# Q and K products of an attention kernel with both parts of y side by side

**Profiler page.** How to read it: one execution, slowest core, us unless ns; L and a number is a source line. 1 busy time by engine, 2 the same in 40 slices (tenths; PEclk the granted TensorE clock), 3 DMA queues, 4 the chain that set the end, 5 groups by cost and what they waited for, 6 DMA issues and landing times. The chain is left out here.

```text
span 2285.7 us, 53588 instructions
## 1 busy us (share of the span) xinstructions
PE 2238.9 (98%) x20966; PEld 2001.7 (88%) x20966; DVE 1353.1 (59%) x2072; ACT 403.5 (18%) x699; POOL 971.9 (43%) x606
## 2 busy tenths in 40 slices
PE   6999999999999999999999989999999999999999
PEld 5999999999989899999999868888888888888887
DVE  4456566665656575656566666555555655555554
ACT  3111101111111111111111222222222222222221
POOL 1553434343434344343434454444444444444442
PEclk8999999999999999999999999999999999999999
DMA  6321212121222212121212267777777777777773
GB/s 205 129 90 61 87 56 87 66 85 67 81 72 71 81 65 87 61 89 55 95 57 74 73 173 210 198 207 206 190 201 197 192 197 196 198 191 193 207 198 123
DMA packets 183771, 295.37 MB, mean 129 GB/s; under 512 B 30693, under 2 KB 113637, under 8 KB 183525
## 3 DMA queue, kind: packets, MB, share of 16 engines
q1 hardware_dynamic: 183596, 292.62, 43.6%
HBM read 172.74 MB, written 119.80 MB: 128 GB/s over the span
## 5 line engine op out<-in xcount | busy, mean ns | idle before, releaser
L1323 PE MATMUL qkv_ps<-y_lo,wqk_hi 128*128 128x256 f32 x2048 | 575.4, 281 | 10.7 <-issue 10.7
L1323 PE MATMUL qkv_ps<-y_hi,wqk_hi 128*128 128x256 f32 x2048 | 579.3, 283 | 0.4 <-POOL y_lo L623 0.4
L1323 PE MATMUL qkv_ps<-y_hi,wqk_lo 128*128 128x256 f32 x2048 | 575.2, 281 | 0.0
L1323 PEld LDWEIGHTS qkv_ps<-y_hi,wqk_lo 128*128 128x128 f32 x2048 | 385.9, 188 | 11.9 <-issue 11.9
L1323 PEld LDWEIGHTS qkv_ps<-y_hi,wqk_hi 128*128 128x128 f32 x2048 | 385.9, 188 | 5.3 <-issue 1.2
L1323 PEld LDWEIGHTS qkv_ps<-y_lo,wqk_hi 128*128 128x128 f32 x2048 | 385.9, 188 | 1.1
L710 POOL TENSOR_TENSOR conv_lo<-conv,conv_hi 128x512 fp32r<-128x512 f32 x128 | 176.5, 1400 | 385.7 <-ACT conv_hi L869 385.7
L623 POOL TENSOR_TENSOR y_lo<-y_sum,y_hi 128x512 fp32r<-128x512 f32 x128 | 176.0, 1397 | 285.3 <-ACT y_hi L795 285.3
L615 POOL TENSOR_TENSOR scores<-scores,masked 128x512 f32<-128x512 f32 x64 | 82.6, 1290 | 476.7 <-DVE scores L1014 476.7
L632 POOL TENSOR_TENSOR xb<-x_sb,bo_sb 128x1024 f32<-128x1024 f32 x64 | 252.9, 3952 | 6.4 <-DMA xb_d<-xb 6.4
L1050 DVE STREAM_TRANSPOSE probs_t<-scores 32x256 f32<-32x256 f32 x512 | 223.2, 436 | 9.5
(11 more groups left out here) (160 smaller groups left out, 4044.2 us busy)
## 6 DMA issues: line engine op xcount, KB each, us to landing
x_sb<-in_x_dram SPq DMA_DIRECT2D x64, 512.0 KB, 4.3
xb_d<-xb SPq DMA_DIRECT2D x64, 512.0 KB, 3.3
x<-xb_d SPq DMA_DIRECT2D x64, 512.0 KB, 4.4
x_d<-x SPq DMA_DIRECT2D x64, 512.0 KB, 4.5
win<-x_d SPq DMA_DIRECT2D x512, 64.0 KB, 3.9
x_res<-x_d SPq DMA_DIRECT2D x64, 512.0 KB, 4.3
out_dram<-result SPq DMA_DIRECT2D x64, 512.0 KB, 2.9
vals_d<-vals SPq DMA_DIRECT2D x64, 256.0 KB, 2.0
```

Of the source, the lines that this page charges most:

```text
L1323: last = pe.matmul(qkv_ps[i % 2][:, half * 2 * P:(half + 1) * 2 * P], w[:, h, cols], y[:, slot, h, :], start=(n == 0), stop=(n == 3 * HC - 1))
```

**Old kernel.**

| what | value |
|---|---|
| time, median of 3 runs (lowest to highest) | 2285.02 us (2284.39 to 2291.53) |
| the profiled execution's own time, and its span | 2287.45 us, 2285.7 us |
| TensorE matmul busy | 2238.9 us (98%) |
| VectorE, ScalarE, GpSimd busy | 59%, 18%, 43% |
| VectorE's eviction of a Q/K bank (L998), 128 of them | 688 ns each |
| last TensorE start of a Q/K matmul (L1323) | 1289.9 us |
| idle time of TensorE before L1323, "issue" | 23.8 us in 30 places |
| same, waiting on GpSimd's low part of y | 1.3 us |
| granted TensorE clock, 60 to 1250 us | 1.00 |

**Reference program.**

```python
# x: [128, 64, 1024]; every batch element has a 64 x 64 mixing matrix and 8 heads of 64
y   = einsum('boi,bih->boh', agg_w, x) + agg_b[:, :, None]      # agg_w: softmax mix of 8 experts
qkv = y @ w_qkv.T + b_qkv                                       # 1024 -> 3 * 512
scores = where(causal, einsum('bhfc,bhtc->bhft', k, q), -10000) ; attn = softmax(scores, axis=-2)
x = x + einsum('bhft,bhfc->bhtc', attn, v) @ w_o.T + b_o
x = x + scale * (grouped_conv(x) @ (2 * kernel - 1))            # 9 taps, 4 groups
```

**Change tried.** The high and low parts of y become one tensor in which they lie side by side for each of the eight 128-row slices. For Q and K the upper weights are multiplied with both at once (512 columns: the left half of a bank gets high by high, the right half low by high), and the lower weights with the high part alone (256 columns), added to the right half. A bank now holds 128 outputs, so Q and K take eight parts instead of four. The right half (the small sums) is evicted first, by ScalarE with the bias into `qk_t`; then VectorE adds the left half to it in place. The places of these evictions in ScalarE's and VectorE's order, and the counts that other waits use, follow from that; VectorE's probability transposes are cut in two halves around an eviction. Some tensors move in SBUF, with the same sizes.

```diff
-    y_hi = sb("y_hi", [P, 2, HC, 2 * P], F32R)
-    y_lo = sb("y_lo", [P, 2, HC, 2 * P], F32R)
+
+    y = sb("y", [P, 2, HC, 2, 2 * P], F32R)
+    HIGH, LOW = 0, 1
...
+            def small_sums(q, *parts):
+
+                for i in parts:
+                    if isinstance(q, int) and q == 0 and i == 0:
+                        act.wait_ge(bias_in, 16 * (2 * HP + 1))
+                    act.wait_ge(qkv_acc, QP * q + i + 1)
+                    if live(q - 1, QUADS):
+                        act.wait_ge(scores_acc, 2 * q)
+                    nc.scalar.activation(qk_t[:, i, :], qkv_ps[i % 2][:, 2 * P:4 * P], ACT.Identity,
+                                         bias=qk_bias[:, i:i + 1]).then_inc(qk_low, 1)
+
             def high_part(t, r, c, slot):
                 if live(r - 2, QUADS):
-                    act.wait_ge(qkv_acc, 6 * (r - 1))
+                    act.wait_ge(qkv_acc, QP * (r - 1))
                 for b in range(2):
                     cols = slice(c * P + SEQ * b, c * P + SEQ * b + SEQ)
                     act.wait_ge(y_added, 2 * t + b + 1)
-                    nc.scalar.activation(y_hi[:, slot, :, cols], y_sum[:, :, rows_of(b)], ACT.Copy).then_inc(y_high, 1)
+                    nc.scalar.activation(y[:, slot, :, HIGH, cols], y_sum[:, :, rows_of(b)], ACT.Copy).then_inc(y_high, 1)
...
             def step(r, c):
                 q = at(r, c, 0)[0]
                 early = isinstance(q, int) and q == 0
-                if live(q - 1, QUADS):
+                now, past, coming = live(q, QUADS), live(q - 1, QUADS), live(q + 1, QUADS)
+                if now:
+                    small_sums(q, 0, 1, 2)
+                if past:
                     exponent(*pair(q - 1, 1))
-                if live(q + 1, QUADS):
+                if now:
+                    small_sums(q, 3)
+                if coming:
                     high_part(*pair(q + 1, 0), at(r, c, 1)[2])
+                if now:
+                    small_sums(q, 4, 5)
                 if early:
-                    wo_copy(0, 1, 2, 3)
-                if live(q - 1, QUADS):
+                    wo_copy(0, 1)
+                if now:
+                    small_sums(q, 6, 7)
+                if early:
+                    wo_copy(2, 3)
+                if past:
                     values_out(*pair(q - 1, 0))
-                if live(q + 1, QUADS):
+                if coming:
                     high_part(*pair(q + 1, 1), at(r, c, 1)[2])
                 if early:
                     wo_copy(4, 5)
...
-            def qk_part_out(q, i):
-                if isinstance(q, int) and q == 0 and i == 0:
-                    dve.wait_ge(bias_in, 16 * (2 * HP + 1))
-                dve.wait_ge(qkv_acc, 6 * q + i + 1)
-                if live(q - 1, QUADS):
-                    dve.wait_ge(scores_acc, 2 * q)
-                nc.vector.tensor_tensor(qk_t[:, 2 * i:2 * i + 2, :],
-                                        qkv_ps[i % 2][:, :].rearrange("p (a n) -> p a n", a=2),
-                                        qk_bias[:, 2 * i:2 * i + 2].unsqueeze(2).to_broadcast([P, 2, 2 * P]),
-                                        ALU.add).then_inc(qkv_out, 1)
+            def qk_part_out(q, *parts):
+                for i in parts:
+                    if isinstance(q, int) and q == 0 and i == 0:
+                        dve.wait_ge(bias_in, 16 * (2 * HP + 1))
+                    dve.wait_ge(qk_low, 2 * HP * q + i + 1)
+                    nc.vector.tensor_tensor(qk_t[:, i, :], qkv_ps[i % 2][:, 0:2 * P], qk_t[:, i, :],
+                                            ALU.add).then_inc(qkv_out, 1)
...
             def step(r, c, closing=False):
                 q = at(r, c, 0)[0]
-                if live(q - 1, QUADS):
+                now, past, coming = live(q, QUADS), live(q - 1, QUADS), live(q + 1, QUADS)
+                if past:
                     normalise(*pair(q - 1, 0))
-                    turn_probs(*pair(q - 1, 0))
-                if live(q, QUADS):
+                    turn_probs(*pair(q - 1, 0), 0)
+                if now:
                     qk_part_out(q, 0)
-                if live(q - 1, QUADS):
+                if past:
+                    turn_probs(*pair(q - 1, 0), 1)
+                if now:
+                    qk_part_out(q, 1)
+                if past:
                     cut(*pair(q - 1, 1))
+                if now:
+                    qk_part_out(q, 2)
+                if past:
                     shift(*pair(q - 1, 1))
-                if live(q, QUADS):
-                    qk_part_out(q, 1)
-                if live(q + 1, QUADS):
+                if now:
+                    qk_part_out(q, 3)
+                if coming:
                     add_bias(*pair(q + 1, 0))
                 if closing:
                     bands_low_part()
-                if live(q - 1, QUADS):
+                if past:
                     normalise(*pair(q - 1, 1))
-                    turn_probs(*pair(q - 1, 1))
-                if live(q, QUADS):
-                    qk_part_out(q, 2)
+                if now:
+                    qk_part_out(q, 4)
+                if past:
+                    turn_probs(*pair(q - 1, 1), 0)
+                if now:
+                    qk_part_out(q, 5)
+                if past:
+                    turn_probs(*pair(q - 1, 1), 1)
+                if now:
+                    qk_part_out(q, 6)
                 if closing:
                     vals_low_part(0, 0, 1, 2, 3)
-                if live(q, QUADS):
-                    qk_part_out(q, 3)
-                if live(q + 1, QUADS):
+                if now:
+                    qk_part_out(q, 7)
+                if coming:
                     add_bias(*pair(q + 1, 1))
...
             def bank_ready(q, i):
                 if isinstance(q, int) and q == 0:
-                    pe.wait_ge(wt_lo, min(4 * (i + 1), 2 * FT) if i < 4 else 2 * FT)
+                    pe.wait_ge(wt_lo, min(2 * (i + 1), 2 * FT) if i < 2 * HP else 2 * FT)
                     pe.wait_ge(chain_dve, 16)
-                if not isinstance(q, int) or 6 * q + i >= 2:
-                    pe.wait_ge(qkv_out, 6 * q + i - 1)
-
-            def qk_part(q, i, slot):
-                if i == 0:
-                    pe.wait_ge(y_low, 4 * (q + 1))
-                bank_ready(q, i)
-                for half in range(2):
-                    cols = slice((2 * i + half) * P, (2 * i + half + 1) * P)
-                    n = 0
+                if not isinstance(q, int) or QP * q + i >= 2:
+                    pe.wait_ge(qkv_out, QP * q + i - 1)
+
+            def qk_part(q, slot, *parts):
+                for i in parts:
+                    if i == 0:
+                        pe.wait_ge(y_low, 4 * (q + 1))
+                    bank_ready(q, i)
+
+                    both, small = qkv_ps[i % 2][:, :], qkv_ps[i % 2][:, 2 * P:4 * P]
+                    cols = slice(i * P, (i + 1) * P)
                     for h in range(HC):
-                        for w, y in ((wqk_hi, y_hi), (wqk_hi, y_lo), (wqk_lo, y_hi)):
-                            last = pe.matmul(qkv_ps[i % 2][:, half * 2 * P:(half + 1) * 2 * P], w[:, h, cols], y[:, slot, h, :],
-                                             start=(n == 0), stop=(n == 3 * HC - 1))
-                            n += 1
-                last.then_inc(qkv_acc, 1)
+                        if h > 0:
+                            pe.matmul(small, wqk_lo[:, h - 1, cols], y[:, slot, h - 1, HIGH, :], start=False, stop=False,
+                                      skip_group_check=True)
+                        if h == HC - 1:
+                            pe.matmul(small, wqk_lo[:, h, cols], y[:, slot, h, HIGH, :], start=False, stop=False,
+                                      skip_group_check=True)
+                        last = pe.matmul(both, wqk_hi[:, h, cols], y[:, slot, h, :, :].rearrange("p a n -> p (a n)"),
+                                         start=(h == 0), stop=(h == HC - 1), skip_group_check=True)
+                    last.then_inc(qkv_acc, 1)
...
                 if live(q, QUADS):
-                    qk_part(q, 0, slot)
-                    qk_part(q, 1, slot)
+                    qk_part(q, slot, 0, 1, 2, 3)
                 if live(q + 1, QUADS):
                     mix_x(*pair(q + 1, 0))
                 if closing:
                     turn_bands()
                 if live(q, QUADS):
-                    qk_part(q, 2, slot)
+                    qk_part(q, slot, 4, 5)
                 if early:
                     turn_wo(0, 1)
                 if live(q, QUADS):
-                    qk_part(q, 3, slot)
+                    qk_part(q, slot, 6, 7)
                 if early:
                     turn_wo(2, 3)
```

More of the change, by code:

```diff
@@ L42 @@
 PARTS = 3
+QP = 2 * HP + 2
 KS = PARTS * PARTS * EXPERTS
@@ L59 @@
 X_AT = SUM_AT + 8 * KB
-WQK_AT = X_AT + 8 * KB + 32
-WO_AT = WQK_AT - 32 + KB // 2
+WQK_AT = X_AT + 8 * KB
+WO_AT = WQK_AT + KB // 2
 LOW_AT = WO_AT + 56 * KB
```

(66 more changed lines are left out.)

**Estimate beforehand.** TensorE was taken as the bound in the changed stage: 17 us saved by wide matmuls, about 22 us lost to part 6's wait for a bank, giving 2290 us, with a range of 2266 to 2311 us.

**After the run.** Change in run time: -0.16%.

| | before | changed |
|---|---|---|
| time, median of 20 runs each (lowest to highest) | 2288.59 us (2284.39 to 2291.53) | 2283.75 us (2280.76 to 2290.01) |
| profiled execution: own time, span | 2287.45 us, 2285.7 us | 2284.0 us, 2282.3 us |

The ratio is 0.9984 with a 95% interval of 0.9978 to 0.9990: the changed kernel is faster by 0.16%, 2.3 to 5.0 us; the medians lie 4.8 us apart.

The account below looks back on a forecast made before the run.

Parts of the forecast that it names:

- The columns multiplied stay the same, so there is no more to be had.: Q and K matmuls: one of 512 columns for two of 256 saves 17 us over 32 steps, and nothing further.
- it starts a matmul as soon as the one before lets it: In the stage changed, TensorE is the bound, starting matmuls back to back while the other engines wait for it.
- wide matmuls save a little: Q and K: each 512-column matmul replacing two of 256 saves 0.008 us, at 64 places a step: 0.5 us.
- the eviction by two engines holds up TensorE at one bank: Banks let go only after ScalarE, then VectorE: part 6 waits 0.5 to 0.9 us each step, 16 to 29 in all.
- Where the chain starts: End of part 1 of Q and K: its eviction by ScalarE and VectorE was estimated at 1.1 us, 0.3 of it delay.
- no other part waits: Q and K parts other than part 6 get their banks in time, part 5 by only 0.4 us.
- The strongest way to the other side: Quicker hand-over or shorter subtraction on the eviction chain: no part waits and the time is 2268 us.
- a quicker hand-over: ScalarE passes an eviction to VectorE faster than assumed; then no part waits and the time is 2268 us.
- a subtraction of 0.7 us: VectorE's subtraction of the row maxima runs in 0.7 us, as once earlier in the timeline; no part waits, 2268 us.

**Why the prediction missed the direction.**

Forecast were 2290 us against the 2285.02 us that the kernel before had in its first three runs, so slightly slower: 17 us saved in matmuls, about 22 us lost waiting for a bank. Measured was a gain: 2288.59 to 2283.75 us, ratio 0.9984 (0.9978 to 0.9990).

**The step that failed: "The columns multiplied stay the same, so there is no more to be had."** There was more. The 28 middle steps run in a loop with two steps in its body. After each jump back to its head TensorE makes the 14 to 16 matmuls that it has and then stalls, until 2.9 us (before) or 2.7 us (changed) after the step's start on average. The matmuls at hand cover 1.9 us before and 2.4 us in the changed kernel, where half of them have 512 columns; the stalls fell from 13.3 to 3.4 us. The forecast took TensorE as never held up ("it starts a matmul as soon as the one before lets it"), though the profile before showed idle time by "issue" at just this line: 23.8 us in 30 places, of which 10.7 us in 13 places stand before matmuls and the rest are the same pauses at the weight loads. This is the main cause of the net gain: at the loop's head a step fell from 39.48 to 38.81 us, everywhere else in the loop it rose from 38.53 to 38.68. With four steps per turn of the loop instead of two, so with half the jumps, the kernel before took 2282.24 us and the changed one 2282.46: the gain is gone. Of the 0.76 us by which the mean stall fell, 0.55 come from what the matmuls at hand last, and 0.2 from an earlier start after it, whose cause stays open. What brings the stall is not shown beyond this, that it goes with the jump.

**That wide matmuls save a little was right, the size too large.** Forecast were 0.5 us a step and 17 us over 32 steps; measured are 0.41 us a step and 12 us over 30 steps. With the 512 columns split again into twice 256, and all else as changed, the kernel took 2301.76 us, 18 us more. Of these the start distance explains 13; 14 are longer stalls, and shorter waits give 9 back.

**That the eviction by two engines holds up TensorE at one bank was right, place and mechanism.** A bank is emptied by ScalarE and then VectorE, which has softmax work ahead of it. The forecast followed VectorE's order (mask, subtraction, bias of y, normalisation, then the addition for part 4 of the eight parts) to a wait of 0.5 to 0.9 us in front of part 6 in each step, 16 to 29 us in all. Measured are 0.58 us in a clear step and 15 us in all, just under that range, as the stalls behind the loop's head take some of it. With three additions on VectorE put one place earlier, and ScalarE's operation for the first of them too, the kernel took 2268.72 us: the wait is gone, and it is worth 15 us. Where the chain starts was a little off: in the step traced part 1's addition started at 1036.58 us, when VectorE's transposes had just ended, and not when ScalarE's part was ready (1036.27 us).

**That no other part waits was right.** It held even for part 5, for which the forecast left 0.4 us in hand.

**The strongest way to the other side** was given as 2268 us if no part waited, by a quicker hand-over or by a subtraction of 0.7 us in place of 3.7, "as once earlier". Neither came. The 0.69 us are those of the other subtraction of the same step, the same in each step of the loop; the one on this chain took 3.68 to 3.70 us in each before, and 3.0 to 3.4 us in the changed kernel. When the wait was taken away by the order of the operations the kernel took 2268.72 us, but that the numbers meet is luck: 2268 was 17 us of matmuls below 2285, while 2268.72 is 20 us below 2289.01, with 12 us from matmuls, 10 from stalls and some 2 lost elsewhere.

Three terms were off in one sum: 10 us of shorter stalls left out, a wait 7 us too large, and 5 us too much credited to the matmuls.

In short: wide matmuls gave 12 us and shorter stalls 10 us, the banks' shorter turn took 15 us, and the rest of the program 4 us, which the other traces show as scatter. That leaves 3 us between the two profiled executions; between the medians there are 5 us.

**What to carry to other kernels.**

When a bank fills in half the time, each of its evictions has to be found a place in the evicting engines' order again: count from the end of one part over everything that stands ahead of its eviction to the start of the part after next. Here three additions on VectorE and one operation on ScalarE, each one place earlier, were worth 15 us, three times what the change itself brought. And when TensorE shows idle time by "issue" always the same number of matmuls into a loop's body, price it: longer matmuls behind the jump cover part of it, and more steps in the body make it rarer. Read idle time of matmuls and of weight loads apart, as both can show the same pause.

**What was not expected of the hardware.**

- After a jump back TensorE runs 14 to 16 matmuls, stops, and goes on 2.9 us after the step's start on average before, 2.7 in the changed kernel and 3.0 in that without the pairing. The matmuls at hand last 1.9, 2.4 and 1.7 us, and the stall is about the difference: 1.0, 0.3 and 1.4 us on average.
- A wait in the profile's row can be half of what it costs: 0.32 us of idle pipeline where the start was 0.48 us late and the next matmul another 0.10.
- A matmul of 512 columns starts the next after 0.23 us, one of 256 after 0.118: doubling the width saves only 0.008 us each time. So the pairing paid nearly as much by the stalls behind the jumps, 10 us, as by the matmuls themselves, 12 us.
